# A quantised FFN: scales moved from the weights to the eviction, and the down products split and interleaved

### What does this kernel compute?

```python
w[k, n] = q[k, n] * s[g, n] - (z[g, n] + 1) * s[g, n]      # g = k // 128
Wg, Wu = dequant(gate), dequant(up)        # 512 x 1376, four groups
Wd = dequant(down)                         # 1376 x 512, eleven groups
gate, up = x2 @ Wg, x2 @ Wu
inter = gate * sigmoid(gate) * up
out = (inter @ Wd).astype(float16)
x = layernorm(x + out)
```

### Which lines change?

Gate and up weights stay whole numbers, unpacked once and kept for all quarters in a type that TensorE takes in one pass. Each of the four input groups has a bank of its own; two products (tokens' high and low part) go into it. ScalarE evicts banks 0 and 1 with the scale of the group, VectorE multiplies banks 2 and 3 by theirs and adds, and GpSimd adds the two halves. ScalarE applies the gate's function, GpSimd multiplies gate and up, and the result is split into a high part (ScalarE) and a low part (VectorE). The down weights are split once, in the first quarter; their products are three for each token tile and step, two steps behind the gate and up products, in four banks that collect over a quarter. The order of unpacking is now gate, up, down of a step in turn. The normalisations of a quarter go into steps 1 to 4 of the next one, and for the last quarter behind the last step. The adapter's products (LoRA) move to other steps of the second quarter.

```diff
-        def gate_up(q, m):
...
-                for k in range(KT):
-                    pe.matmul(PS[:, bk + s % 2, :], hi[:, k, :], x1h[:, k, :], start=(k == 0), stop=False)
-                    pe.matmul(PS[:, bk + s % 2, :], lo[:, k, :], x1h[:, k, :], start=False, stop=False)
-                    ins = pe.matmul(PS[:, bk + s % 2, :], hi[:, k, :], x1l[:, k, :], start=False, stop=(k == KT - 1))
...
+        def products(s, kind):
...
+            for k in range(KT):
+                if m == 0 and kind == 0:
+                    pe.wait_ge(sem("x1T"), 4 * q + 4)
+                elif k < 2:
+                    pe.wait_ge(sem("y_act"), 2 * v - 1 + k)
+                else:
+                    pe.wait_ge(sem("y_dve"), 2 * v - 3 + k)
...
+                pe.matmul(PS[:, YB + k, :], ints[:, kind, m, k, :], x1h[:, k, :], start=True, stop=False)
+                pe.matmul(PS[:, YB + k, :], ints[:, kind, m, k, :], x1l[:, k, :], start=False,
+                          stop=True).then_inc(sem("y"), 1)
+        def down(s, half):
...
+                pe.matmul(bank, inth[s % HELD][0:M, cols], Wdh[0:M, m, :], start=(m == 0), stop=False)
+                pe.matmul(bank, inth[s % HELD][0:M, cols], Wdl[0:M, m, :], start=False, stop=False)
+                ins = pe.matmul(bank, intl[s % HELD][0:M, cols], Wdh[0:M, m, :], start=False, stop=(m == FM - 1))
...
+                s = q * FM + m
+                late = s - 1 if m == 0 else s - 2
+                if q and m == 0:
+                    for t in range(4 * q, 4 * q + 4):
+                        x1_transpose(t)
+                    down(s - 2, 0)
+                    down(s - 2, 1)
+                products(s, 0)
+                if late >= 0 and not (q and m == 1) and not (q == 0 and m < 2):
+                    down(late, 0)
+                products(s, 1)
+                if late >= 0 and not (q and m == 1) and not (q == 0 and m < 2):
+                    down(late, 1)
...
     def scalar_ffn():
+        def scaled(s, kind):
+            m, v = s % FM, 2 * s + kind
+            for k in range(2):
+                act.wait_ge(sem("y"), 4 * v + k + 1)
+                if k == 0 and v >= 2:
+                    act.wait_ge(sem("summed"), v - 1)
+                act.activation(part[kind][k][:], PS[:, YB + k, :], ACT.Copy,
+                               scale=gs[:, kind, m, k:k + 1]).then_inc(sem("y_act"), 1)
...
     def vector_ffn():
+        def scaled(s, kind):
+            m, v = s % FM, 2 * s + kind
+            for k in range(2, KT):
+                acc = part[kind][k - 2][:]
+                dve.wait_ge(sem("y"), 4 * v + k + 1)
+                dve.wait_ge(sem("y_act"), 2 * v + k - 1)
+                dve.scalar_tensor_tensor(acc, PS[:, YB + k, :], gs[:, kind, m, k:k + 1], acc, ALU.mult,
+                                         ALU.add).then_inc(sem("y_dve"), 1)
...
+                if q == 0 and m + 1 < FM:
+                    dequant(3 * m + 3)
+                scaled(s, 0)
+                if q == 0 and m + 1 < FM:
+                    dequant(3 * m + 4)
+                if m:
+                    inter_lo(s - 1)
+                scaled(s, 1)
+                if q == 0 and m + 1 < FM:
+                    dequant(3 * m + 5)
+                if q and 1 <= m <= 4:
+                    norm(4 * q - 5 + m)
...
     def gpsimd_ffn():
+                if q == 0:
+                    weight(m)
+                summed(s, 0)
+                if q == 0:
+                    weight_lo(m)
+                summed(s, 1)
+                inter_product(s)
+                if q and 1 <= m <= 4:
+                    gpsimd_layer_norm(1, 4 * q - 5 + m, "ffn")
...
+        for t in range(12, 16):
+            gpsimd_layer_norm(1, t, "ffn")
```

More of the change, by code:

```diff
@@ L84, in build_in @@
     RING = 3
-    qpack = [sb(ctx, f"qpack{i}", [P, 512], I32) for i in range(RING)]
-    zrep = [sb(ctx, f"zrep{i}", [P, 512], F16) for i in range(RING)]
-    gsc = [sb(ctx, f"gsc{i}", [P, 512], F16) for i in range(RING)]
+    packed = sb(ctx, "packed", [P, 3 * 512 + 6 * 256])
+    qpack = [packed[:, 512 * i:512 * i + 512].bitcast(I32) for i in range(RING)]
+    zrep = [packed[:, 1536 + 256 * i:1792 + 256 * i].bitcast(F16) for i in range(RING)]
+    gsc = [packed[:, 2304 + 256 * i:2560 + 256 * i].bitcast(F16) for i in range(RING)]
     nib_par = sb(ctx, "nib_par", [P, 2], I32)
@@ L175, in build_in @@
     ccol = sb(ffn, "ccol", [P, KT])
-    cdiag = sb(ffn, "cdiag", [P, KT, P])
     ones = sb(ffn, "ones", [P, P])
-    ints = sb(ffn, "ints", [P, 2 * FM, 512], F16)
-    scales = sb(ffn, "scales", [P, 2 * FM, 512], F16)
+    ints = sb(ffn, "ints", [P, 2, FM, KT, P], F32R)
+    gs16 = sb(ffn, "gs16", [P, 2, FM, KT], F16)
+    gs = sb(ffn, "gs", [P, 2, FM, KT])
     dints = sb(ffn, "dints", [P, 512], F16)
-    Wd = sb(ffn, "Wd", [P, FM, D])
+    wtmp = sb(ffn, "wtmp", [P, D])
+    cdiag = wtmp[:].rearrange("p (k n) -> p k n", k=KT)
+    Wdh = sb(ffn, "Wdh", [P, FM, D], F32R)
+    Wdl = sb(ffn, "Wdl", [P, FM, D], F32R)
     nib = sb(ffn, "nib", [P, 512], I32)
[L183 to L186, removed]
     x1h = sb(ffn, "x1h", [P, KT, QUARTER], F32R)
     x1l = sb(ffn, "x1l", [P, KT, QUARTER], F32R)
-    inter = sb(ffn, "inter", [P, FM, QUARTER])
-    gate = [sb(ffn, f"gate{i}", [P, QUARTER]) for i in range(2)]
-    y16 = [sb(ffn, f"y16{i}", [P, D], F16) for i in range(2)]
+    part = [[sb(ffn, f"part{kind}{i}", [P, QUARTER]) for i in range(2)] for kind in range(2)]
+    gate = sb(ffn, "gate", [P, QUARTER])
+    up = sb(ffn, "up", [P, QUARTER])
+    inter = sb(ffn, "inter", [P, QUARTER])
+    HELD = 3
+    inth = [sb(ffn, f"inth{i}", [P, QUARTER], F32R) for i in range(HELD)]
+    intl = [sb(ffn, f"intl{i}", [P, QUARTER], F32R) for i in range(HELD)]
+    y16 = [sb(ffn, f"y16{i}", [P, D], F16) for i in range(4)]
     ffn.close()
@@ L239, in index_done, with held_free @@
         eng.wait_ge(sem("zeros"), 16)
+    def held_free(eng, s):
+        q, m = divmod(s - HELD, FM)
+        if m == FM - 1:
+            eng.wait_ge(sem("down"), 4 * q + 4)
+        else:
+            eng.wait_ge(sem("down_part"), (FM - 1) * q + m + 1)
     def attention_done(eng):
@@ L461, in x1_transpose @@
         def x1_transpose(t):
[L462 to L465, removed]
+            if t >= 4 and t % 4 < 2:
+                pe.wait_ge(sem("y_act"), 4 * FM * (t // 4) - 1 + t % 4)
+            elif t >= 4:
+                pe.wait_ge(sem("y_dve"), 4 * FM * (t // 4) - 3 + t % 4)
             for k in range(KT):
-                m = pe.transpose(PS[:, XB + t % 2, k * P:(k + 1) * P], X[:, t, k * P:(k + 1) * P], ident[:])
+                m = pe.transpose(PS[:, YB + t % 4, k * P:(k + 1) * P], X[:, t, k * P:(k + 1) * P], ident[:])
@@ L484, in down @@
[L484 to L495, removed]
+        def products(s, kind):
+            q, m = divmod(s, FM)
+            v = 2 * s + kind
+            if q == 0:
+                pe.wait_ge(sem("diff"), unit_at[(kind, m)] + 1)
+            for k in range(KT):
[3 more added lines that the diff above has]
+                    pe.wait_ge(sem("y_act"), 2 * v - 1 + k)
+                else:
+                    pe.wait_ge(sem("y_dve"), 2 * v - 3 + k)
+                if s == ADAPT + 1 and kind == 0:
+                    pe.wait_ge(sem("effW"), k + 1)
+                if s == ADAPT + 7 and kind == 0 and k == 0:
+                    pe.wait_ge(sem("ccol"), 1)
+                if s == ADAPT + 9 and kind == 0 and k == 0:
+                    pe.wait_ge(sem("Wf"), 1)
+                pe.matmul(PS[:, YB + k, :], ints[:, kind, m, k, :], x1h[:, k, :], start=True, stop=False)
+                pe.matmul(PS[:, YB + k, :], ints[:, kind, m, k, :], x1l[:, k, :], start=False,
+                          stop=True).then_inc(sem("y"), 1)
@@ new lines, in down @@
+        def down(s, half):
+            q, m = divmod(s, FM)
+            M = P if m < FM - 1 else FLAST
+            if half == 0:
+                pe.wait_ge(sem("inter_lo"), s + 1)
+                if q == 0:
+                    pe.wait_ge(sem("weight_lo"), m + 1)
+            for i in (2 * half, 2 * half + 1):
+                cols = slice(i * P, (i + 1) * P)
+                if m == 0 and q >= 1:
+                    pe.wait_ge(sem("y16"), 4 * (q - 1) + i + 1)
+                bank = PS[:, DB + i, :]
+                pe.matmul(bank, inth[s % HELD][0:M, cols], Wdh[0:M, m, :], start=(m == 0), stop=False)
+                pe.matmul(bank, inth[s % HELD][0:M, cols], Wdl[0:M, m, :], start=False, stop=False)
+                ins = pe.matmul(bank, intl[s % HELD][0:M, cols], Wdh[0:M, m, :], start=False, stop=(m == FM - 1))
+                if m == FM - 1:
+                    ins.then_inc(sem("down"), 1)
+                elif half == 1 and i == 3:
+                    ins.then_inc(sem("down_part"), 1)
@@ L497, in lora_product @@
         def lora_product(k):
+            if k < 2:
+                pe.wait_ge(sem("y_act"), 4 * ADAPT + 3 + k)
+            else:
```

(207 more changed lines are left out.)

84 lines of the change are left out of this document (25 added, 59 removed).

### What does the profiler show before the change?

The page is one execution under the profiler, slowest core; times in us unless marked ns, Lnnn a source line. Parts: engine busy times, 40 slices in busy tenths (PEclk is TensorE's granted clock), DMA queues, the critical chain, the costliest instruction groups (busy, mean ns, idle before and its releaser), DMA issues.

```text
span 2078.6 us, 28226 instructions
## 1 busy us (share of the span) xinstructions
PE 1920.9 (92%) x10096; PEld 1378.4 (66%) x10096; DVE 1215.9 (58%) x3592; ACT 839.9 (40%) x2283; POOL 566.3 (27%) x512
## 2 busy tenths in 40 slices
PE   8998968999999999999977799999996999999986
PEld 7887856777777778777755557575845555555442
DVE  2888777666666666666877523332414665666652
ACT  2322235555655666555642113121301444444441
POOL 0000012333333333333442423242411021222222
PEclk9999989999999999999998899999998999999998
DMA  5000030101101010200005500000002212222200
GB/s 182 12 21 11 11 122 1 41 1 42 38 4 42 1 42 1 64 1 1 1 21 170 170 1 0 1 1 1 0 0 78 58 48 57 53 58 58 58 12 15
DMA packets 50589, 77.81 MB, mean 37 GB/s; under 512 B 7889, under 2 KB 26994, under 8 KB 50452
## 3 DMA queue, kind: packets, MB, share of 16 engines
q1 hardware_dynamic: 50452, 76.02, 12.4%
HBM read 52.37 MB, written 4.23 MB: 27 GB/s over the span
## 4 chain that ended last, share of the span: by engine, by line
PE 70%; DVE 8%; issue 2%; POOL 2%; DMA 2%; ACT 1%; SPq 1%; DVEq 0%; POOLq 0%; ACTq 0%
PE PS L493 7%; PE PS L410 5%; PE PS L398 4%; PE PS L655 3%; PE PS L386 3%; PE PS L676 3%; PE PS L479 3%; PE PS L685 3%; PE PS L481 3%; PE PS L480 3%; PE PS L423 3%; PE PS L424 3%; PE PS L425 3%; PE PS L644 3%; PE PS L370 3%
## 5 line engine op out<-in xcount | busy, mean ns | idle before, releaser
L1474 POOL TENSOR_TENSOR prob<-prob,rsum 128x512 f32<-128x512 f32 (+1 forms) x128 | 190.5, 1488 | 422.7 <-DVE rsum L1181 422.7
L832 ACT ACTIVATE prob<-prob,nmax 128x128 f32<-128x128 f32 (+1 forms) x512 | 226.2, 446 | 0.0
L1366 DVE TENSOR_REDUCE gmax<-PS 128x2 f32<-128x512 f32 x256 | 164.3, 684 | 73.8 <-PE PS L623 73.8
L1448 POOL TENSOR_TENSOR rstd<-stat,minus_half 128x1 f32<-128x1 f32 x64 | 35.7, 558 | 592.8 <-DVE stat L1058 592.8
L962 ACT ACTIVATE gp<-PS 128x512 f32<-128x512 f32 x256 | 139.0, 597 | 121.9 <-PE PS L644 121.6
L479 PE MATMUL PS<-x1h,whi 128*128 128x512 f32 x352 | 147.6, 419 | 24.7 <-DVE wlo L1264 23.1
L493 PE MATMUL PS<-Wd,inter 128*128 128x512 f32 (+1 forms) x352 | 153.7, 593 | 2.1 <-DVE inter L1273 2.1
L1175 DVE CUSTOM_DVE_ANT_0 prob<-PS,mask 128x128 f32<-128x128 f32 (+1 forms) x512 | 151.8, 353 | 5.0 <-PE PS L386 1.8
L480 PE MATMUL PS<-x1h,wlo 128*128 128x512 f32 x352 | 143.5, 408 | 0.0
L481 PE MATMUL PS<-x1l,whi 128*128 128x512 f32 x352 | 143.0, 406 | 0.0
L1264 DVE TENSOR_TENSOR wlo<-wtmp,whi 128x512 fp32r<-128x512 f32 x88 | 72.8, 827 | 117.3 <-ACT whi L883 117.2
(11 more groups left out here) (183 smaller groups left out, 4435.5 us busy)
## 6 DMA issues: line engine op xcount, KB each, us to landing
qpack<-in_qpack SPq DMA_DIRECT2D x33, 256.0 KB, 2.9
wt_o<-in_o_w SPq DMA_DIRECT2D x8, 1024.0 KB, 7.9
qs<-qhi SPq DMA_DIRECT2D x64, 128.0 KB, 2.4
zrep<-zeros SPq DMA_DIRECT2D x33, 128.0 KB, 3.8
XT<-in_xT SPq DMA_DIRECT2D x8, 512.0 KB, 3.6
wq_i<-in_wq_i SPq DMA_DIRECT2D x4, 1024.0 KB, 11.4
wt_qn<-in_qnT SPq DMA_DIRECT2D x8, 512.0 KB, 3.5
X<-in_x SPq DMA_DIRECT2D x4, 1024.0 KB, 9.0
```

Source lines behind the costliest of these rows:

```text
L832: ins = act.activation(p, p, ACT.Exp, bias=nmax[i % 3][:, h:h + 1], scale=-1.0, accum_out=psum_[i % 3][:, h:h + 1])
L1366: dve.tensor_reduce(gmax[t % 2][:, :, p2, g], PS[:, GS + a_, :].rearrange("p (h n) -> p h n", h=2), AX.X, ALU.max, negate=True).then_inc(s ...
L1474: pool.tensor_tensor(p, p, rsum[i % 3][:].unsqueeze(2).broadcast_to([P, HC, nk]), ALU.mult).then_inc(sem("prob"), 1)
```

### How fast was the old version?

| | |
|---|---|
| time, median of 3 (range) | 2084.04 us (2082.82 to 2087.11) |
| the profiled execution's time, its span | 2080.12 us, 2078.6 us |
| TensorE, VectorE, ScalarE, GpSimd busy | 92%, 58%, 40%, 27% of the span |
| FFN in the chain of waits: first scale load, last normalisation's end | 1085.22, 1561.62 us |
| first down product, last down record's start | 1199.5, 1555.7 us |

### Faster or slower?

Change in run time: -3.4%.

The changed kernel took 2016.7 us (median of 4, 2007.31 to 3035.8) against 2083.76 us for the kernel before, a ratio of 0.966 (95% interval 0.962 to 0.9701). In the comparison to which that one belongs the median was 2016.53 us against 2082.86 us, ratio 0.9675 (0.965 to 0.97): a gain of 66 us.

What follows compares the result with a forecast made beforehand. The prediction took TensorE to bound the FFN, with VectorE binding the first quarter: 68 us less in quarters two to four, 42 less in the first, 15 back at the end, 95 less in sum, giving 1988 us, range 1955 to 2030.

Steps and rivals of the forecast that it cites:

- Later quarters and the end: Quarters two to four stay TensorE-bound, 246 us against 314, 68 less; the longer end gives 15 back.
- steps of 6.6 us: Quarters two to four: a step holds 28 TensorE products at 0.235 us, some 6.6 us; 33 steps are 218 us.
- 6 us at a quarter's change: At each of three quarter changes, transposes behind the last eviction add 6 us.
- the other engines fit under TensorE's time: Per step ScalarE 3.6 us, VectorE 3.5, GpSimd 3.8 (5.9 to 6.5 with a normalisation), all under 6.6 us.
- The end: After the last quarter: two down steps, then four normalisations in a row on GpSimd, some 20 us in place of 5.4.
- VectorE binds: First quarter: unpackings plus 3.5 us make about 9 us a step; 115 us in all against 157, 42 less.
- 5 us of contention: First quarter: 5 us in all added for contention, beside 100 us for eleven steps and 10 to start.
- The down products: Per quarter, 44 full-precision down products at about 0.9 us become 132 split ones, at 0.235 us each.
- The way to the other side: Evictions serialise: steps of 12.2 us, FFN 570 us against 476, about 2175 us; chance of slower 0.05.

### Why was the prediction right, and where it missed?

**The main cause.** The kernel gets 66 us faster mainly because TensorE makes two passes instead of three for the gate and up products. Taking just that pass out of the kernel before, in its old order, made it 52 us faster (2085.98 to 2033.95 us); putting a third pass back into the changed kernel cost 38.8 us; and with the third pass and the full-precision down products both back, the changed order took 2072.88 us, half a per cent below the kernel before (ratio 0.9952, 0.9933 to 0.9971). All else that the change does (the new order, the weights kept over the quarters, the scales at the eviction) is worth about that half per cent together; the trace has this gain ahead of and in the first quarter, where down products run while VectorE unpacks.

**Later quarters and the end: right as a sum.** The prediction took 68 us from quarters two to four and gave 15 back at the end, 53 us together. From the first gate of the second quarter to the last normalisation the traces have 320.0 us before and 268.3 after, 51.7 us less. Its steps of 6.6 us with 6 us at a quarter's change were in truth 4.4 to 8.8 us and a change of 13.0 to 14.5 us between two gates; a plain quarter (the third, without adapter products) came to 82.0 us, against 11 x 6.6 + 6 = 78.6. That the sum came so near is in part luck: from first gate to first gate the second quarter took 97.7 us against 78.6 + 10 = 88.6, the fourth with the end 88.6 against 11 x 6.6 + 20 = 92.6, and one of the three quarter changes in the prediction's sum, 6 us, lies ahead of this stretch. Nor did the other engines fit under TensorE's time in every step, as the prediction had it: GpSimd, for which it had 5.9 to 6.5 us in a step with a normalisation, was busy for 21.27 of the 21.98 us of three such steps. The end was seen rightly: from the last gate and up product to the last normalisation's end it takes 21 us, against some 20, and four normalisations stand one behind another on GpSimd, in the chain of waits of the changed kernel:

```profile
1480.38 2.08 POOL X L1519
1482.45 0.54 POOL rstd L1513
1482.99 0.10 issue
1483.08 2.35 POOL X L1519
...
1488.77 2.09 POOL X L1519
```

**The first quarter: the step that failed.** "VectorE binds" was right (91.31 of 93.00 us busy), its size wrong. The prediction had about 9 us a step and 5 us of contention in all, 115 us with the start. The steps take 11.6 us, and the stretch with its start 141.7 us against 156.8 before: 15.1 us less in place of 42. That is 27 of the 28 us by which the gain fell short of the 95 forecast. The prediction priced passes by means of a kernel in which GpSimd had less to do at that time; the changed kernel gives GpSimd five passes a step there, and five of VectorE's seven passes between SBUF operands in a step then take 1.32 to 1.77 us instead of 0.53 to 0.73. With those GpSimd passes cut to 8 of 512 columns, order and waits unchanged, the step fell to 7.0 us and the kernel to 1967.7 us, 48.8 us less. A row that warned of this was in the trace before: unpacking passes of 1.43 us in the chain of waits, against a mean of 596 ns:

```profile
1103.86 1.43 DVE nib L1255
```

The Trainium skill has the rule for it, in "SBUF — State Buffer", section "Who interferes with whom": a VectorE instruction with two SBUF inputs contends with a GpSimd instruction that reads SBUF, and the second to issue blocks until the first is through. The trace agrees for the two-input passes of the first quarter beside GpSimd's additions and products: they end 0.54 to 0.56 us after the GpSimd pass that ran at their start. It does not agree beside GpSimd's normalisation in the third quarter, where by the records a two-input pass (the low part) began 0.08 us after it, took 0.72 us and ended 1.78 us before it did:

```profile
1340.29 2.58 POOL L1519 TENSOR_SCALAR X<-X,mv,rstd 128x512 f32<-128x512 f32 x1
1340.37 0.72 DVE L1328 TENSOR_TENSOR intl<-inter,inth 128x512 fp32r<-128x512 f32 x1 [0.75 <-ACT inth L935]
```

The same section of the Trainium skill says that a VectorE instruction with at most one SBUF input, outside the two-port modes, does not contend. The first pass of unpacking has one tensor input and took 1.32 us where a GpSimd pass had begun before it and 0.53 us where it began first; which mode it ran in no run here shows.

**The down products: right in direction, worth nothing here.** The prediction counted three split products as cheaper than one in full precision (0.7 us against 0.9) and took that as time. Put back alone, the full-precision product left the time where it was (2016.76 against 2016.53 us): a plain quarter has about 9 us in which TensorE waits or runs at the lower clock, and the longer product fills that first. The term was in the sum, and its 24 us (as estimated for that run) are not measurable in the changed kernel by themselves; beside the third pass they are, as 2055.35 us against 2072.88 shows.

**The way to the other side,** evictions that serialise into steps of 12.2 us, did not come: the later steps take 4.4 to 8.8 us, since the down products of an earlier step give TensorE other work; that this is the reason is argued from the order of the products and was not tested.

### What carries over to other kernels?

When work moves from TensorE to VectorE and GpSimd, don't add their pass times engine by engine: price VectorE's passes between SBUF operands by rows in which GpSimd works at the same time, or place GpSimd's work where VectorE reads PSUM (a pair of such evictions kept 1.41 us beside a GpSimd product of 1.30 us). A pass taken from a bound engine is worth its length only until that engine's waits show; two savings on one engine can each look like nothing, or too little, when undone alone, so undo them together as well. Where operands are whole numbers small enough to be exact, scales can wait for the eviction, and the pass for their low part goes.

### What did the runs show that was not expected?

- VectorE's two-input passes in SBUF do not slow down by a share beside GpSimd's additions and products: in the first quarter most begin 0.35 to 0.51 us after such a pass began and end 0.54 to 0.56 us behind its end (1.52 to 1.78 us instead of 0.68 to 0.73). The later quarters have it too: there the low part takes up to 1.83 us. Evictions with a PSUM operand and one in SBUF keep 0.7 us each, also where a GpSimd product runs beside them.
- GpSimd's own passes in a step of the first quarter take 1.33 to 1.74 us, where an addition of the same size took 1.26 us behind the FFN of the kernel before.
- An idle time of about 2 us at a quarter's change is followed by a granted clock of 0.56 in the changed kernel, and products 0.43 us apart; with more TensorE work in the same quarter (the third pass, or the full-precision down product) the clock stays at 1.00 over the whole quarter. With fewer passes, the clock gives a small part of the gain back: eight spacings of 0.43 us in place of 0.23 us in the third quarter are about 1.6 us, an estimate.
